# Field-pair products on one core: loads from the third block on issued by ScalarE into a queue of its own

## The chip, the cores and the metric

The kernel runs on one core of a Trainium2 chip. The metric is the time of one execution in microseconds (us). The kernel before took 1358.94 us, the median of 3 runs (1358.54 to 1361.59).

## The reference

```
proj = jnp.einsum('bfe,fde->bfd', inputs_A, W)              # A: (2048, 32, 64), W: (32, 64, 64)
p = proj[:, :, None, :] * inputs_B[:, None, :, :]           # (2048, 32, 32, 64)
return p.reshape(B_, F_ * F_, E_)                           # (2048, 1024, 64)
```

All is float32. Each field of A is multiplied by its own 64 x 64 matrix, and each of the 32 projected fields is then multiplied, element by element, with each of the 32 fields of B. The output has 536.9 MB, 16 times A and B together.

## The kernel before

The batch of 2048 is cut into 16 blocks of 128 rows, one row per partition. A block has 8 groups of 4 fields. For each group TensorE transposes the 4 fields of A (line 189, into `t_psum`), ScalarE copies them to SBUF (`a_t`, line 159), and TensorE projects them (line 201, into one of 4 PSUM buffers `proj`). VectorE then makes the products in 16 chunks of 2 fields a block (`CHUNKS`, line 248): one instruction multiplies 2 projected fields with all 32 fields of B and writes 128 x 4096 numbers into one of 8 slots of `products`. SyncE waits for the semaphore `multiplied` and issues the store of the chunk (line 118), 2 MB each, 16 KB to a partition. A slot is free again when its store has landed (`stored`, waited for in front of line 248).

A and B of a block, 1 MB each and 8 KB to a partition, go into one of two input slots (`a_in`, `b_in`; block n in slot n mod 2). SyncE loads blocks 0 and 1 at the start. After the 16 stores of block n it waits until TensorE has transposed the whole of A of block n (`a_transposed`), and issues the loads of block n + 2 into the same slot (lines 102 and 105, called from lines 122 to 124). So loads and stores stand in one queue, in the order of the code, and a load comes behind the stores that are still under way. TensorE waits for A of the next block (`a_loaded`) after it has transposed group 7 and before it projects it (line 212); VectorE waits for B (`b_loaded`) at a block's start (line 228).

How far the engines may run ahead is set by the buffers: TensorE projects group k only when the products of group k - 4 are multiplied (line 199), ScalarE copies group k when TensorE has transposed it and projected group k - 2 (lines 156 and 158). ScalarE does these copies and nothing else: 16 trips of 8 groups (function `trip`, two blocks a trip, lines 161 to 168).

Of the kernel before, what the change touches and what calls it, by code (L numbers as in the profile page):

```python
# [5 lines left out]
def bass_field_pair_products(nc: bass.Bass, A: bass.AP, B: bass.AP, W: bass.AP, out: bass.AP):  # L21
# [7 lines left out]
    IN_SLOTS = 2  # L29
    TRIPS = BLOCKS // IN_SLOTS  # L30
# [3 lines left out]
    GROUPS = F // GROUP  # L34
# [4 lines left out]
    CHUNKS = F // FIELDS  # L39
    GROUP_CHUNKS = GROUP // FIELDS  # L40
    OUT_SLOTS = 8
    CHUNK = FIELDS * FE

    a_dram = A.rearrange("(n p) f e -> n p (f e)", p=P)
    b_dram = B.rearrange("(n p) f e -> n p (f e)", p=P)
# [3 lines left out]
    with ExitStack() as ctx:  # L49
        def sb(name, shape):  # L50
            return ctx.enter_context(nc.sbuf_tensor(name, shape, fp32))
# [4 lines left out]
        def sem(name):  # L56
            return ctx.enter_context(nc.semaphore(name))
# [4 lines left out]
        a_in = sb("a_in", [P, IN_SLOTS, FE])  # L62
        b_in = sb("b_in", [P, IN_SLOTS, FE])
        a_t = sb("a_t", [E, 2, GROUP * P])
        products = sb("products", [P, OUT_SLOTS, CHUNK])

# [10 lines left out]
        a_loaded = [sem(f"a_loaded{s}") for s in range(IN_SLOTS)]  # L77
        b_loaded = [sem(f"b_loaded{s}") for s in range(IN_SLOTS)]
        w_transposed = sem("w_transposed")
        w_copied = sem("w_copied")  # L80
        a_transposed = sem("a_transposed")
        a_copied = sem("a_copied")
        projected = sem("projected")
        multiplied = sem("multiplied")
# [6 lines left out]
        @block.gpsimd  # L91
        def _(pool):

            nc.gpsimd.memset(ident[:], 0.0).then_inc(ident_zeroed, 1)  # L94
            pool.wait_ge(ident_zeroed, 1)
            nc.gpsimd.affine_select(out=ident[:], in_=ident[:], compare_op=ALU.not_equal, fill=1.0, base=0,  # L96
                                    pattern=[[-1, P]], channel_multiplier=1).then_inc(ident_ready, 1)

        @block.sync
        def _(sp):  # L100
            def load_a(n, s):
                sp.dma_start(a_in[:, s, :], a_dram[n, :, :]).then_inc(a_loaded[s], 16)

            def load_b(n, s):
                sp.dma_start(b_in[:, s, :], b_dram[n, :, :]).then_inc(b_loaded[s], 16)

            def trip(t, first_trip, prefetch):
                for s in range(IN_SLOTS):
                    n = t * IN_SLOTS + s
                    for c in range(CHUNKS):  # L110
                        e0 = 0
                        if first_trip and s == 0 and c == 0:
                            e0 = FE
                            sp.wait_ge(first_field_multiplied, 1)
                            sp.dma_start(out_dram[0, 0, :, 0:e0],
                                         products[:, 0, 0:e0]).then_inc(first_field_stored, 16)
                        sp.wait_ge(multiplied, n * CHUNKS + (c + 1))
                        sp.dma_start(out_dram[n, c, :, e0:CHUNK],  # L118
                                     products[:, c % OUT_SLOTS, e0:CHUNK]).then_inc(stored[c % OUT_SLOTS], 16)
                    if prefetch:  # L120

                        sp.wait_ge(a_transposed, n * GROUPS + GROUPS)
                        load_a(n + IN_SLOTS, s)
                        load_b(n + IN_SLOTS, s)

            g0, half = GROUP * E, FE // 2
            sp.dma_start(b_in[:, 0, 0:half], b_dram[0, :, 0:half]).then_inc(b_first_loaded, 16)  # L129
            sp.dma_start(w_in[:, 0:1, :], w_dram[:, 0:1, :]).then_inc(w_first_loaded, 16)  # L130
            sp.dma_start(a_in[:, 0, 0:g0], a_dram[0, :, 0:g0]).then_inc(a_first_loaded, 16)
            sp.dma_start(b_in[:, 0, half:FE], b_dram[0, :, half:FE]).then_inc(b_loaded[0], 16)
            sp.dma_start(w_in[:, 1:GROUPS, :], w_dram[:, 1:GROUPS, :]).then_inc(w_rest_loaded, 16)
            sp.dma_start(a_in[:, 0, g0:FE], a_dram[0, :, g0:FE]).then_inc(a_loaded[0], 16)
            for s in range(1, IN_SLOTS):
                load_a(s, s)
                load_b(s, s)
            trip(0, True, True)
            with sp.Fori(1, TRIPS - 1) as t:
                trip(t, False, True)  # L140
            trip(TRIPS - 1, False, False)
            sp.wait_ge(first_field_stored, 16)
            for s in range(OUT_SLOTS):
                sp.wait_ge(stored[s], 16 * (BLOCKS * CHUNKS // OUT_SLOTS))

        @block.scalar
        def _(act):
            def group(k, g, first):

                if first:  # L150
                    act.wait_ge(w_transposed, g + 1)
                    nc.scalar.copy(  # L152
                        w_t[:, g * GROUP:(g + 1) * GROUP, :].rearrange("e s (h r) -> e r s h", r=D_ROWS),
                        w_psum[g % 2][:, 0:GROUP * E].rearrange("e (r s h) -> e r s h", r=D_ROWS, s=GROUP),
                    ).then_inc(w_copied, 1)
                act.wait_ge(a_transposed, k + 1)
                if not first or g >= 2:
                    act.wait_ge(projected, k - 1)
                nc.scalar.copy(a_t[:, g % 2, :], t_psum[g % 2][:]).then_inc(a_copied, 1)  # L159

            def trip(t, first_trip):
                for s in range(IN_SLOTS):
                    for g in range(GROUPS):
                        group((t * IN_SLOTS + s) * GROUPS + g, g, first_trip and s == 0)

            trip(0, True)
            with act.Fori(1, TRIPS) as t:
                trip(t, False)

        @block.tensor  # L170
        def _(pe):
# [106 lines left out]
```

## Time and profile before

| | |
|---|---|
| median of 3 runs | 1358.94 us (1358.54 to 1361.59) |
| profiled execution, span | 1354.7 us |
| VectorE busy | 1129.5 us (83%) |
| TensorE busy (matmul) | 381.2 us (28%) |
| ScalarE busy | 78.5 us (6%) |
| DMA queue q1, share of 16 engines | 99.6% |
| moved | 571.07 MB, mean 422 GB/s |

The span goes from the first to the last instruction of the profiled execution; the runs' times also hold what lies around it. Busy shares are means over the span. The DMA share is that of all 16 DMA engines of the core. "Landing" is the time from a transfer's issue until its last byte is in place, its waiting in the queue included. "SPq" in a row is SyncE's queue of instructions.

### The profile page before, as it was taken

The page shows a single profiled execution, that of the slowest core. Times are in us where ns is not written, and L with a number is a line of the kernel's source. Part 1 is how long each engine was busy: PE and PEld are TensorE (multiplying, and loading weights), DVE is VectorE, ACT ScalarE, POOL GpSimd, SP SyncE. Part 2 cuts the span into 40 slices and gives each one's busy share as a digit, 9 for nine tenths or more (in the row PEclk, how much of TensorE's full clock was granted, in tenths as well). Part 3 has the DMA queues.
Part 4 walks back from the last instruction along what each step waited for, and adds up shares of the span by engine and source line. Part 5 has one row for each costly group of instructions (what it writes and reads, how often), then busy time and mean ns, then how long its engine had stood idle before and what let it go on. Part 6 is the DMA issues. An engine that isn't in the chain of part 4 may idle for free.

```text
span 1354.7 us, 5238 instructions
## 1 busy us (share of the span) xinstructions
PE 381.2 (28%) x1552; PEld 298.1 (22%) x1552; DVE 1129.5 (83%) x257; ACT 78.5 (6%) x137; POOL 0.7 (0%) x6
## 2 busy tenths in 40 slices
PE   6333322323223232232222322223222332223200
PEld 4222212212222122222222222222222222222200
DVE  7999979879798897988979789797897978979980
ACT  2100000000000000000000000000000000000000
POOL 0000000000000000000000000000000000000000
DMA  9999999999999999999999999999999999999996
GB/s 375 432 402 430 430 426 431 418 432 431 421 430 417 431 431 424 432 417 432 431 421 432 415 432 429 425 432 413 432 429 427 432 414 433 427 425 431 432 431 278
DMA packets 42968, 571.07 MB, mean 422 GB/s; under 512 B 4688, under 2 KB 5840, under 8 KB 6224
## 3 DMA queue, kind: packets, MB, share of 16 engines
q1 hardware_dynamic: 42960, 570.97, 99.6%
q8 instruction: 4, 0.07, 0.0%
q14 instruction: 4, 0.03, 0.0%
HBM read 34.08 MB, written 536.87 MB: 421 GB/s over the span
## 4 chain that ended last, share of the span: by engine, by line
DMA 77%; DVE 17%; issue 2%; PE 0%; SPq 0%; ACT 0%; DVEq 0%
DMA out_dram<-products 77%; DVE products L248 17%; DMA w_in<-in_L_rec_W_dram 0%; PE proj L201 0%; DVE products L246 0%; SPq L118 0%; PE t_psum L189 0%; PE w_psum L181 0%; ACT a_t L159 0%; SPq L129 0%; DVEq L233 0%; DVEq L236 0%
## 5 line engine op out<-in xcount | busy, mean ns | idle before, releaser
L248 DVE TENSOR_TENSOR products<-proj,b_in 128x4096 f32<-128x4096 f32 (+1 forms) x256 | 1127.3, 4415 | 180.3 <-DMA out_dram<-products 180.1
L201 PE MATMUL proj<-w_t,a_t 64*128 64x64 f32 x1024 | 250.7, 423 | 893.4 <-DVE products L248 889.0
L201 PEld LDWEIGHTS proj<-w_t,a_t 64*128 64x128 f32 x1024 | 227.6, 325 | 950.7 <-DVE products L248 758.4
L159 ACT COPY a_t<-t_psum 64x512 f32<-64x512 f32 x128 | 74.1, 579 | 1170.5 <-PE t_psum L189 1170.5
L189 PE MATMUL t_psum<-ident,a_in 128*64 128x128 f32 x512 | 135.7, 418 | 1.6 <-DMA a_in<-in_r_inputs_A_dram 1.6
L189 PEld LDWEIGHTS t_psum<-ident,a_in 128*64 128x64 f32 x512 | 69.0, 158 | 26.4 <-DMA a_in<-in_r_inputs_A_dram 2.0
L246 DVE TENSOR_TENSOR products<-proj,b_in 128x2048 f32<-128x2048 f32 x1 | 2.3, 2292 | 10.0 <-PE proj L201 10.0
L181 PE MATMUL w_psum<-ident,w_in 128*64 128x128 f32 x16 | 5.0, 417 | 6.8 <-DMA w_in<-in_L_rec_W_dram 6.8
L152 ACT COPY w_t<-w_psum 64x256 f32<-64x256 f32 x8 | 3.1, 384 | 25.1 <-PE w_psum L181 25.1
L181 PEld LDWEIGHTS w_psum<-ident,w_in 128*64 128x64 f32 x16 | 1.5, 142 | 7.6 <-issue 5.7
L152 ACT ACT_TABLE_LOAD x1 | 1.3, 1283 | 0.7 <-PEq L266 0.7
L96 POOL TENSOR_SCALAR_AFFINE_SELECT ident<-ident 128x128 f32<-128x128 f32 x1 | 0.3, 294 | 0.2 <-POOL ident L94 0.2
L94 POOL MEMSET ident<- 128x128 f32 x1 | 0.2, 205 | 0.3 <-POOLq L266 0.3
L266 POOL MEMSET const-bfloat16-1.0<- 128x1 bf16 x1 | 0.1, 102 | 0.0
L266 POOL MEMSET const-uint8-127<- 128x1 uint8 x1 | 0.1, 102 | 0.0
L266 POOL MEMSET const-float32-0.0<- 128x1 f32 x1 | 0.1, 99 | 0.2 <-issue 0.2
L266 POOL MEMSET const-float32-1.0<- 128x1 f32 x1 | 0.1, 99 | 0.0
## 6 DMA issues: line engine op xcount, KB each, us to landing
out_dram<-products SPq DMA_DIRECT2D x255, 2048.0 KB, 34.6
a_in<-in_r_inputs_A_dram SPq DMA_DIRECT2D x15, 1024.0 KB, 36.9
b_in<-in_r_inputs_B_dram SPq DMA_DIRECT2D x15, 1024.0 KB, 39.1
out_dram<-products SPq DMA_DIRECT2D x2, 1024.0 KB, 8.3
b_in<-in_r_inputs_B_dram SPq DMA_DIRECT2D x2, 512.0 KB, 5.1
a_in<-in_r_inputs_A_dram SPq DMA_DIRECT2D x1, 896.0 KB, 10.0
w_in<-in_L_rec_W_dram SPq DMA_DIRECT2D x1, 448.0 KB, 8.3
a_in<-in_r_inputs_A_dram SPq DMA_DIRECT2D x1, 128.0 KB, 4.3
```

The source lines that it names most:

```text
L94: nc.gpsimd.memset(ident[:], 0.0).then_inc(ident_zeroed, 1)
L96: nc.gpsimd.affine_select(out=ident[:], in_=ident[:], compare_op=ALU.not_equal, fill=1.0, base=0, pattern=[[-1, P]], channel_multiplier=1) ...
L152: nc.scalar.copy(w_t[:, g * GROUP:(g + 1) * GROUP, :].rearrange("e s (h r) -> e r s h", r=D_ROWS), w_psum[g % 2][:, 0:GROUP * E].rearrange ...
L159: nc.scalar.copy(a_t[:, g % 2, :], t_psum[g % 2][:]).then_inc(a_copied, 1)
L181: last = nc.tensor.transpose(w_psum[g % 2][:, r * P:(r + 1) * P], w_in[:, g, r * E:(r + 1) * E], ident[:])
L189: last = nc.tensor.transpose(t_psum[g % 2][:, q * P:(q + 1) * P], a_in[:, s, col:col + E], ident[:])
L201: last = nc.tensor.matmul(proj[g % PROJ_SLOTS][:, q * E:(q + 1) * E], a_t[:, g % 2, q * P:(q + 1) * P], w_t[:, g * GROUP + q, :], start=Tr ...
L246: nc.vector.tensor_tensor(o[:, 0:r0], p_chunk[:, 0:r0], b_all[:, 0:r0], ALU.mult).then_inc(first_field_multiplied, 1)
L248: nc.vector.tensor_tensor(o[:, r0:FIELDS], p_chunk[:, r0:FIELDS], b_all[:, r0:FIELDS], ALU.mult).then_inc(multiplied, 1)
L266: nc = _bacc.Bacc("TRN2", target_bir_lowering=False, num_devices=1)
```

## The change

SyncE issues no loads after block 1: its queue then holds only stores. ScalarE gets a function `load_next(n, s)`, called in block n after the copy of group 5 (`LOAD_GROUP`): it waits until all of block n - 1 is multiplied and issues A and B of block n + 1 into the slot that block n - 1 used. It does so in blocks 1 to 14. The loops of both engines are cut to fit: SyncE's needs no last trip of its own any more, ScalarE's now has one. Everything else is the same; the line numbers of the changed kernel are lower by 15 at the top, since blank lines are gone there.

```diff
--- before.py
+++ after.py
@@ -40,6 +25,7 @@
     GROUP_CHUNKS = GROUP // FIELDS
     OUT_SLOTS = 8
     CHUNK = FIELDS * FE
+    LOAD_GROUP = 5
 
     a_dram = A.rearrange("(n p) f e -> n p (f e)", p=P)
     b_dram = B.rearrange("(n p) f e -> n p (f e)", p=P)
@@ -104,7 +90,7 @@
             def load_b(n, s):
                 sp.dma_start(b_in[:, s, :], b_dram[n, :, :]).then_inc(b_loaded[s], 16)
 
-            def trip(t, first_trip, prefetch):
+            def trip(t, first_trip):
                 for s in range(IN_SLOTS):
                     n = t * IN_SLOTS + s
                     for c in range(CHUNKS):
@@ -117,12 +103,6 @@
                         sp.wait_ge(multiplied, n * CHUNKS + (c + 1))
                         sp.dma_start(out_dram[n, c, :, e0:CHUNK],
                                      products[:, c % OUT_SLOTS, e0:CHUNK]).then_inc(stored[c % OUT_SLOTS], 16)
-                    if prefetch:
-
-                        sp.wait_ge(a_transposed, n * GROUPS + GROUPS)
-                        load_a(n + IN_SLOTS, s)
-                        load_b(n + IN_SLOTS, s)
-
 
 
             g0, half = GROUP * E, FE // 2
@@ -135,10 +115,9 @@
             for s in range(1, IN_SLOTS):
                 load_a(s, s)
                 load_b(s, s)
-            trip(0, True, True)
-            with sp.Fori(1, TRIPS - 1) as t:
-                trip(t, False, True)
-            trip(TRIPS - 1, False, False)
+            trip(0, True)
+            with sp.Fori(1, TRIPS) as t:
+                trip(t, False)
             sp.wait_ge(first_field_stored, 16)
             for s in range(OUT_SLOTS):
                 sp.wait_ge(stored[s], 16 * (BLOCKS * CHUNKS // OUT_SLOTS))
@@ -158,14 +137,22 @@
                     act.wait_ge(projected, k - 1)
                 nc.scalar.copy(a_t[:, g % 2, :], t_psum[g % 2][:]).then_inc(a_copied, 1)
 
-            def trip(t, first_trip):
+            def load_next(n, s):
+                act.wait_ge(multiplied, n * CHUNKS)
+                act.dma_start(a_in[:, s, :], a_dram[n + 1, :, :]).then_inc(a_loaded[s], 16)
+                act.dma_start(b_in[:, s, :], b_dram[n + 1, :, :]).then_inc(b_loaded[s], 16)
+
+            def trip(t, first_trip, last_trip):
                 for s in range(IN_SLOTS):
                     for g in range(GROUPS):
                         group((t * IN_SLOTS + s) * GROUPS + g, g, first_trip and s == 0)
-
-            trip(0, True)
-            with act.Fori(1, TRIPS) as t:
-                trip(t, False)
+                        if g == LOAD_GROUP and not (first_trip and s == 0) and not (last_trip and s == IN_SLOTS - 1):
+                            load_next(t * IN_SLOTS + s, (s + 1) % IN_SLOTS)
+
+            trip(0, True, False)
+            with act.Fori(1, TRIPS - 1) as t:
+                trip(t, False, False)
+            trip(TRIPS - 1, False, True)
 
         @block.tensor
         def _(pe):
```

What stands on SyncE inside its loop, at the end of a trip's first block and the start of the second, before (names: `out_dram` is the output, `products` the slots, `a_in` and `b_in` the input slots):

```order
L118 DMA out_dram<-products 128x4096
L122 ISA
L102 ISA [waits a_transposed]
L102 DMA a_in<-in_r_inputs_A_dram 128x2048
L105 DMA b_in<-in_r_inputs_B_dram 128x2048
L117 ISA
L118 ISA [waits multiplied]
L118 DMA out_dram<-products 128x4096
```

and at the same place in the changed kernel (line 104 is line 118 of before):

```order
L104 DMA out_dram<-products 128x4096
L103 ISA
L104 ISA [waits multiplied]
L104 DMA out_dram<-products 128x4096
L103 REGISTER_ALU
```

The two loads and the wait for `a_transposed` are gone; the next block's first store follows the last one.

On ScalarE inside its loop, the copies of groups 4 to 7 of a trip's first block, before:

```order
L159 COPY a_t<-t_psum 64x512 [waits projected,a_transposed]
L156 REGISTER_ALU
L159 COPY a_t<-t_psum 64x512 [waits projected,a_transposed]
L156 REGISTER_ALU
L159 COPY a_t<-t_psum 64x512 [waits projected,a_transposed]
L156 REGISTER_ALU
L159 COPY a_t<-t_psum 64x512 [waits projected,a_transposed]
```

and in the changed kernel (line 138 is line 159 of before; lines 142 and 143 are the loads):

```order
L138 COPY a_t<-t_psum 64x512 [waits projected,a_transposed]
L135 REGISTER_ALU
L138 COPY a_t<-t_psum 64x512 [waits projected,a_transposed]
L141 REGISTER_ALU
L142 ISA [waits multiplied]
L142 DMA a_in<-in_r_inputs_A_dram 128x2048
L143 DMA b_in<-in_r_inputs_B_dram 128x2048
L135 REGISTER_ALU
L138 COPY a_t<-t_psum 64x512 [waits projected,a_transposed]
L135 REGISTER_ALU
L138 COPY a_t<-t_psum 64x512 [waits projected,a_transposed]
```

Between the copies of groups 5 and 6 now stand a wait for `multiplied` and the two loads.

## Rows read from the trace of the kernel before

**Rows 1.** The page: busy time, slices of the span, DMA queue, bytes.

```profile
PE 381.2 (28%) x1552; PEld 298.1 (22%) x1552; DVE 1129.5 (83%) x257; ACT 78.5 (6%) x137; POOL 0.7 (0%) x6
...
DMA  9999999999999999999999999999999999999996
GB/s 375 432 402 430 430 426 431 418 432 431 421 430 417 431 431 424 432 417 432 431 421 432 415 432 429 425 432 413 432 429 427 432 414 433 427 425 431 432 431 278
...
q1 hardware_dynamic: 42960, 570.97, 99.6%
...
HBM read 34.08 MB, written 536.87 MB: 421 GB/s over the span
```

**Rows 2.** Chain that ended last; waits: engine, line, releaser, us, times, longest.

```profile
DMA 77%; DVE 17%; issue 2%; PE 0%; SPq 0%; ACT 0%; DVEq 0%
...
DVE products L248 <- DMA out_dram<-products: 180.1, 219, 6.6
...
DVE products L246 <- PE proj L201: 10.0, 1, 10.0
```

**Rows 3.** Timeline of VectorE: start us, duration us, instruction, idle before it.

```profile
680.16 4.42 DVE L248 TENSOR_TENSOR products<-proj,b_in 128x4096 f32<-128x4096 f32 x1 [0.51 <-DMA out_dram<-products]
685.83 4.42 DVE L248 TENSOR_TENSOR products<-proj,b_in 128x4096 f32<-128x4096 f32 x1 [1.25 <-DMA out_dram<-products]
696.56 4.42 DVE L248 TENSOR_TENSOR products<-proj,b_in 128x4096 f32<-128x4096 f32 x1 [6.30 <-DMA out_dram<-products]
701.42 4.42 DVE L248 TENSOR_TENSOR products<-proj,b_in 128x4096 f32<-128x4096 f32 x1 [0.44 <-DMA out_dram<-products]
706.34 4.42 DVE L248 TENSOR_TENSOR products<-proj,b_in 128x4096 f32<-128x4096 f32 x1 [0.50 <-DMA out_dram<-products]
...
764.69 4.42 DVE L248 TENSOR_TENSOR products<-proj,b_in 128x4096 f32<-128x4096 f32 x1 [0.48 <-DMA out_dram<-products]
```

**Rows 4.** Windows: stretch, us, busy of each engine, PEclk, DMA share, GB/s.

```profile
230.94:1158.07 927.13, 260.02 (x1057) 203.10 (x1057) 778.76 (x177) 50.97 (x88) 0.00 (x0) 1.00 1.01 426
671.00:701.00 30.00, 7.76 (x33) 5.82 (x32) 21.48 (x5) 1.74 (x3) 0.00 (x0) 1.00 1.01 421
701.00:731.00 30.00, 8.87 (x36) 6.92 (x36) 26.97 (x7) 1.74 (x3) 0.00 (x0) 1.00 1.01 431
```

**Rows 5.** Timeline of SyncE's queue: start us, duration us, issues.

```profile
79.90 1.25 SPq L102 DMA_DIRECT2D a_in<-in_r_inputs_A_dram  x1
...
230.94 0.96 SPq L102 DMA_DIRECT2D a_in<-in_r_inputs_A_dram  x1
...
651.13 0.83 SPq L102 DMA_DIRECT2D a_in<-in_r_inputs_A_dram  x1
652.06 1.03 SPq L105 DMA_DIRECT2D b_in<-in_r_inputs_B_dram  x1
655.39 80.11 SPq L118 DMA_DIRECT2D out_dram<-products  x16
...
1158.07 0.96 SPq L102 DMA_DIRECT2D a_in<-in_r_inputs_A_dram  x1
...
1162.18 158.04 SPq L118 DMA_DIRECT2D out_dram<-products  x32
```

**Rows 6.** Windows of 5 us at the end (columns as in rows 4).

```profile
1335.00:1340.00 5.00, 0.00 (x0) 0.00 (x0) 0.00 (x0) 0.00 (x0) 0.00 (x0) 1.00 0.88 374
1340.00:1345.00 5.00, 0.00 (x0) 0.00 (x0) 0.00 (x0) 0.00 (x0) 0.00 (x0) 1.00 0.34 147
1345.00:1350.00 5.00, 0.00 (x0) 0.00 (x0) 0.00 (x0) 0.00 (x0) 0.00 (x0) 1.00 0.24 102
1350.00:1355.00 5.00, 0.00 (x0) 0.00 (x0) 0.00 (x0) 0.00 (x0) 0.00 (x0) 1.00 0.11 46
```

**Rows 7.** Timeline of ScalarE and TensorE in the block from 655.39 us.

```profile
653.39 0.58 ACT L159 COPY a_t<-t_psum 64x512 f32<-64x512 f32 x1 [9.13 <-PE t_psum L189]
663.12 0.58 ACT L159 COPY a_t<-t_psum 64x512 f32<-64x512 f32 x1 [9.15 <-PE t_psum L189]
672.88 0.58 ACT L159 COPY a_t<-t_psum 64x512 f32<-64x512 f32 x1 [9.19 <-PE t_psum L189]
682.70 0.58 ACT L159 COPY a_t<-t_psum 64x512 f32<-64x512 f32 x1 [9.23 <-PE t_psum L189]
...
690.31 1.97 PE L201 MATMUL proj<-w_t,a_t 64*128 64x64 f32 x8 [7.65 <-DVE products L248]
```

**Rows 8.** The page: DMA issues, xcount, KB each, us to landing.

```profile
out_dram<-products SPq DMA_DIRECT2D x255, 2048.0 KB, 34.6
a_in<-in_r_inputs_A_dram SPq DMA_DIRECT2D x15, 1024.0 KB, 36.9
b_in<-in_r_inputs_B_dram SPq DMA_DIRECT2D x15, 1024.0 KB, 39.1
...
a_in<-in_r_inputs_A_dram SPq DMA_DIRECT2D x1, 896.0 KB, 10.0
...
a_in<-in_r_inputs_A_dram SPq DMA_DIRECT2D x1, 128.0 KB, 4.3
```

## The prediction

> **What bounds the kernel now.** I read the page's first lines, then the chain of waits, then what the vector engine waits for, then its timeline around one load, and last the DMA share in chosen windows. The busy line shows VectorE at 83% and everything else far below, while the DMA slices read 9 from start to end and queue q1 takes 99.6% of the 16 engines' time [rows 1]. The chain puts 77% on the stores, and the multiplies of line 248 wait 219 times for a store, 180.1 us in total; the one long wait for a projection is at the start [rows 2]. So the span is bytes over rate on the 16 DMA engines, and no compute engine matters while its work stays ahead. The bytes (536.87 MB written, 34.08 MB read) do not change. What can change is the rate, and how evenly the 16 engines carry the work.
>
> The rate in a stretch without loads: multiplies start at 701.42 and 764.69 us with 13 steps between, 4.867 us each, and a store of 2.097 MB in 4.867 us is 431 GB/s, which is what the window 701 to 731 moved [rows 3, 4]. The multiply waits for the engine that finishes a store last, the window counts all engines; the two agree, so in such a stretch all engines go at one pace.
>
> With a load in the stretch they don't. From 680.16 to 696.56 us two multiplies and one pair of loads (2.097 MB, as much as a store) go through: 16.40 us, less two steps of 4.867 is 6.67 for the pair, where 4.87 would do [rows 3]. Over many blocks: loads of line 102 are issued at 230.94 and 1158.07 us, 11 blocks apart, so a block takes 84.28 us [rows 5]. Seventeen units (16 stores and a pair of loads) at 4.867 are 82.74. **Each block loses 1.54 us with its pair of loads.**
>
> Part of this is common to all engines and part is the slowest one's own. The window over those 11 blocks moved 426 GB/s, 395.0 MB in 927.13 us, where 11 blocks hold 11 x 17 x 2.097 = 392.2 MB [rows 4]. The other engines were thus 2.8 MB further on at its end than at its start, 6.5 us at 431 GB/s, 0.59 us a block (0.5 to 0.7 for the rounding of 426). So 0.95 us is lost by the mean engine and 0.59 more by the last. The tail shows the same lead: over the last 20 us the share is 0.88, 0.34, 0.24, 0.11, an idle sum of 5 x (0.12 + 0.66 + 0.76 + 0.89) = 12.2 us per engine, while a queue of stores was still to be finished by a few engines [rows 6]. That is 14 x 0.59 = 8.3 built at the loads in question and some 3 us from the start and the last microsecond.
>
> **The change part by part.** The edit removes 28 loads (14 pairs, for blocks 2 to 15) and 14 waits from SyncE. They cost there 0.74 to 1.26 us of issue each, about 2 us a pair, and the next store is issued 2.3 us after them, when its multiply ends (653.1 against 655.39) [rows 5]. Worth nothing: the store wasn't ready. The SyncE order shows that after the change a store follows a store at the block's end, and 8 stores remain the most that can be in flight, since the 8 product slots are the same.
>
> It adds the same 28 loads to ScalarE, after the copy of group 5, with a wait for `multiplied` at 16 times the block. PE runs ahead of VectorE by a little over three groups: in the block whose stores begin at 655.39 us the copies of groups 4 to 7 start at 653.39, 663.12, 672.88 and 682.70 us [rows 7]. Group 5 is copied after the block's second multiply, so the wait is already met (the block before is multiplied in full) and costs nothing. Two issues of about 1 us each [rows 5] stand before the copy of group 6, which ScalarE begins after 9.19 us of idleness [rows 7]: covered, and if it weren't, only a PE that is three groups early would be late. In the first block and the last there is no load, so 14 pairs remain.
>
> The pair is now issued at about 663.7 us of that block instead of 651.13, and one block ahead of its use instead of two. Who waits for it: PE, before it projects group 7, which in this block begins at 690.31 us [rows 7], 26 us later, and which VectorE wants only for its 15th multiply (about 730 us); and VectorE at the next block's first multiply, some 76 us later. Queued behind the stores the loads land after 36.9 and 39.1 us [rows 8]. In a queue of their own, if rows are taken in turn, 16 load rows of 8 KB per engine go between 16 store rows of 16 KB: three units of 4.867, 14.6 us, so landing at about 679. No wait there. Stores lose this time and get it back after; VectorE has 0.45 us of slack per step only, but its finished stores (7 in flight, 34.6 us from issue to landing [rows 8]) keep all engines fed.
>
> So the whole effect lies in how the DMA engines go through the pair: today in one piece, each engine at the time its own backlog reaches it; afterwards, row by row between stores, all engines at the same time. The trace before has no such mixture, so it is bounded. From below: no loss at all, -1.54 us a block, 14 x 1.54 = 21.6 us. From above: every one of the 16 load rows per engine loses what today a whole pair loses to the mean engine (0.95 us), 15.2 us a block, (15.2 - 1.54) x 14 = 191 us slower. The value I take is nearer the lower end: for the stretch of 671 to 701 us, in which engines that load and engines that store already work side by side, the rate is 421 against 431 GB/s [rows 4], 0.70 us of 30, so mixing as such is cheap; and what the last engine loses beyond the mean depends on it coming to its loads later than the others, which a separate queue ends. I keep the common 0.95 us and drop the 0.59: 14 x 0.59 = 8.3 us. The profiled execution spans 1354.7 us; the median of the runs is 1358.94, 4.2 above it. 1354.7 - 8.3 + 4.2 = **1350.6 us**.
>
> A rule speaks against this gain. In this trace all transfers of the kernel stand in one hardware queue, and it fills the engines to 99.6% [rows 1]. The Trainium skill, DMA: Bandwidth & Descriptors, Rules for kernel authors, says that spreading transfers over issuing engines gives no bandwidth, since all run on the same 16 and interleave. By that rule the sum is 1358.9; the trace agrees in so far as there is no idle engine to win except the tail of 12.2 us. The same page (Queues, rings and completion order) says that an engine takes turns between its queues packet by packet, which is the interleaving I assumed; no row here shows two queues under load.
>
> **The rivals.**
> No difference. The loss belongs to loads as such: the last engine keeps its 0.59 us in a separate queue too. For it: the loss comes back in every one of 11 blocks, whatever the backlog. Against it: the engines agree to 0.1% in stretches without loads. Time 1358.9, within 2.7.
>
> Switching costs (the one on the slow side). Today an engine turns from stores to loads and back once a block; afterwards up to 16 times within some 15 us. If part of the 1.54 us is paid at the turn rather than on the bytes, it multiplies. The place is the data path of each DMA engine; the wait would show as more idle time before the multiplies of line 248. It decides from 1.54 / 16 = 0.096 us a turn, a sixth of a store row (4.867 / 8 = 0.61 us). At 0.2 us a turn, a third of a row, it is 3.2 us a block, (3.2 - 1.54) x 14 = +23, 1382 us. For it: the loss shows only where a load lies between stores (421 against 431 GB/s [rows 4]), and a pair has as many bytes per engine as a store. Against it: every engine makes the same turns, yet 0.59 of the 1.54 us falls on the last ones alone, so not all of it is the price of a turn.
>
> Starved loads. If the second queue were served only when the first is empty, the loads would land only after VectorE has stopped at the next block and the stores have drained: then up to 4 us until the load lands (the one of 128 KB took 4.3 [rows 8]) and a multiply of 4.42 [rows 3] are uncovered, some 8 us a block, 14 x 8 = +112, 1471 us. Against it: nothing in the profile suggests an order of rank; a small chance.
>
> The change takes the loss away in full: 1354.7 - 21.6 + 4.2 = 1337.3, the fast end of my own case.
>
> **How the numbers follow.** Faster by this mechanism, from 1337 to about 1356: 0.48. No difference: 0.19. Switching costs: 0.30, half of it under 1382. Starved: 0.03. What a measurement can tell here is 0.2%, 2.7 us. Faster gets the first case and a little of the second, 0.5; same 0.18; slower 0.32. The range goes from 1336 to 1382, leaving some 0.18 above and next to nothing below; the likeliest case alone would be 1337 to 1356.
>
> **What would show each step.** In the profile after, loads should stand under ScalarE's queue with about 15 us to landing instead of 37 (20 or less: taken in turn; over 60: starved). The block period, from the issues, should be 83.7 us against 84.28; 82.7 says that no loss is left, 86 that turns cost. The last 20 us should show a steeper end (idle sum about 4 us instead of 12.2) if the engines stay together; the same 12 us with the same period is the rival of no difference. Multiply-to-multiply in a load-free stretch should stay at 4.867 us; if it moves, something else is at work. I would be wrong in the main if the tail shrinks and the period grows, for then the mean engine pays for the evenness.

## The result and the profile after

The changed kernel takes 1347.48 us, the median of 4 runs (1346.81 to 1348.18), against 1358.74 us for the kernel before beside it (1356.14 to 1361.59). The ratio is 0.9919, with a 95% interval of 0.9901 to 0.9937: 11.3 us or 0.8% faster. The profiled execution spans 1345.2 us, 9.5 us less than before.

The page of the changed kernel: busy time, slices of the span, and the DMA queues (packets, MB, share of 16 engines), to be held against [rows 1]:

```profile
PE 381.3 (28%) x1552; PEld 297.9 (22%) x1552; DVE 1129.4 (84%) x257; ACT 78.6 (6%) x137; POOL 0.7 (0%) x6
...
DMA  9999999999999999999999999999999999999999
GB/s 371 427 418 428 428 428 429 424 432 421 432 431 419 432 418 429 431 421 432 419 432 430 421 431 421 430 433 419 431 419 431 431 419 431 421 431 431 428 427 396
...
q1 hardware_dynamic: 38928, 541.61, 95.1%
q10 hardware_dynamic: 4032, 29.36, 5.2%
```

Compute is the same to 0.2 us. Slices with a load still dip, to 418 to 424 GB/s where they went down to 402 and 413. The loads have a queue of their own, q10. The last slice is the one that differs: 396 GB/s where it was 278. The multiply's wait for stores is 10.4 us shorter than in [rows 2] (us in total, times, longest), about what the span fell by:

```profile
DVE products L235 <- DMA out_dram<-products: 169.7, 219, 3.2
```

Its timeline around one pair of loads, as [rows 3] (start us, duration, idle before):

```profile
603.17 4.42 DVE L235 TENSOR_TENSOR products<-proj,b_in 128x4096 f32<-128x4096 f32 x1 [0.38 <-DMA out_dram<-products]
...
661.52 4.42 DVE L235 TENSOR_TENSOR products<-proj,b_in 128x4096 f32<-128x4096 f32 x1 [0.37 <-DMA out_dram<-products]
668.45 4.42 DVE L235 TENSOR_TENSOR products<-proj,b_in 128x4096 f32<-128x4096 f32 x1 [2.51 <-DMA out_dram<-products]
675.77 4.42 DVE L235 TENSOR_TENSOR products<-proj,b_in 128x4096 f32<-128x4096 f32 x1 [2.89 <-DMA out_dram<-products]
682.01 4.42 DVE L235 TENSOR_TENSOR products<-proj,b_in 128x4096 f32<-128x4096 f32 x1 [1.81 <-DMA out_dram<-products]
686.79 4.42 DVE L235 TENSOR_TENSOR products<-proj,b_in 128x4096 f32<-128x4096 f32 x1 [0.36 <-DMA out_dram<-products]
```

In one piece the pair made one wait of 6.30 us and one of 1.25; now three steps are stretched to 6.93, 7.32 and 6.24 us, with waits under 3. The step without loads is (661.52 - 603.17) / 12 = 4.862 us, as before. Where the loads are issued (ScalarE's timeline; compare [rows 5, 7]):

```profile
241.57 0.34 ACTq L142 DMA_DIRECT2D a_in<-in_r_inputs_A_dram  x1
...
659.27 0.58 ACT L138 COPY a_t<-t_psum 64x512 f32<-64x512 f32 x1 [9.15 <-PE t_psum L176]
659.49 0.34 ACTq L142 DMA_DIRECT2D a_in<-in_r_inputs_A_dram  x1
659.93 1.20 ACTq L143 DMA_DIRECT2D b_in<-in_r_inputs_B_dram  x1
668.99 0.58 ACT L138 COPY a_t<-t_psum 64x512 f32<-64x512 f32 x1 [9.13 <-PE t_psum L176]
...
1161.07 0.35 ACTq L142 DMA_DIRECT2D a_in<-in_r_inputs_A_dram  x1
```

The copy of group 6 comes after 9.13 us of idleness, as before the change: the two issues, 0.34 and 1.20 us, are covered. The period, the time of a block read from issues 11 blocks apart, is (1161.07 - 241.57) / 11 = 83.59 us against 84.28. DMA windows over those blocks and at the end, as [rows 4, 6]:

```profile
241.57:1161.07 919.50, 259.97 (x1056) 203.13 (x1056) 778.60 (x177) 50.84 (x89) 0.00 (x0) 1.00 1.01 427
1330.00:1335.00 5.00, 0.00 (x0) 0.00 (x0) 0.00 (x0) 0.00 (x0) 0.00 (x0) 1.00 1.01 429
1335.00:1340.00 5.00, 0.00 (x0) 0.00 (x0) 0.00 (x0) 0.00 (x0) 0.00 (x0) 1.00 1.01 429
1340.00:1345.20 5.20, 0.00 (x0) 0.00 (x0) 0.00 (x0) 0.00 (x0) 0.00 (x0) 1.00 0.52 221
```

All engines together are no faster than before, 427 against 426 GB/s, but the tail is a wall: full load to 1340, then an idle sum of 2.5 us, where 12.2 were lost over 20 us. Landing times, as [rows 8]:

```profile
out_dram<-products SPq DMA_DIRECT2D x255, 2048.0 KB, 34.9
a_in<-in_r_inputs_A_dram ACTq DMA_DIRECT2D x14, 1024.0 KB, 12.8
b_in<-in_r_inputs_B_dram ACTq DMA_DIRECT2D x14, 1024.0 KB, 19.8
```

### The profile page after: what moved, and what is told of

The parts are those of the page before. It is cut to its first block, busy times and chain, and to the rows that moved or that the text cites. A ratio compares the mean times of both kernels' runs of the same rounds, so it can differ in the third digit from the quotient of the medians.

```text
span 1345.2 us, 5318 instructions
## 1 busy us (share of the span) xinstructions
PE 381.3 (28%) x1552; PEld 297.9 (22%) x1552; DVE 1129.4 (84%) x257; ACT 78.6 (6%) x137; POOL 0.7 (0%) x6
## 4 chain that ended last, share of the span: by engine, by line
DMA 77%; DVE 17%; issue 3%; PE 0%; SPq 0%; ACT 0%; DVEq 0%
DMA out_dram<-products 77%; DVE products L235 17%; DMA a_in<-in_r_inputs_A_dram 0%; DVE products L233 0%; PE proj L188 0%; SPq L104 0%; PE t_psum L176 0%; ACT a_t L138 0%; SPq L110 0%; SPq L109 0%; DVEq L239 0%; DVEq L220 0%; DVEq L223 0%
## 6 DMA issues: line engine op xcount, KB each, us to landing
a_in<-in_r_inputs_A_dram ACTq DMA_DIRECT2D x14, 1024.0 KB, 12.8
b_in<-in_r_inputs_B_dram ACTq DMA_DIRECT2D x14, 1024.0 KB, 19.8
```

## The experiments

All times are medians, ratios are against the kernel before on the same chip. "Idle at the end" is the mean DMA engine's idle time over the last 45 us of the span, 45 x (1 - share of the window); it says how far the engines have drifted apart. In the window rows the last two numbers are the share and GB/s. "Lead" is a direct measure of the same: the trace records 16 increments of the semaphore for each store, read here as one from each of the 16 DMA engines, and the lead is the time from the first increment of the last store to its last one. Both are of one execution each. The diffs below are excerpts: declarations and loop bounds that follow from them are left out. For the two kernels themselves, before and then after:

```profile
1309.70:1354.70 45.00, 0.00 (x0) 0.00 (x0) 9.27 (x3) 0.00 (x0) 0.00 (x0) 1.00 0.74 316
```

```profile
1300.20:1345.20 45.00, 0.00 (x0) 0.00 (x0) 8.85 (x2) 0.00 (x0) 0.00 (x0) 1.00 0.95 404
```

11.7 us idle before, 2.3 after; a lead of 15.1 us before, 2.0 after. The whole series:

| kernel | us | ratio (95%) | idle at the end | lead |
|---|---|---|---|---|
| before | 1358.74 | 1 | 11.7 | 15.1 |
| after | 1347.48 | 0.9919 (0.9901 to 0.9937) | 2.3 | 2.0 |
| e1 SyncE's queue, mid-block | 1358.73 | 1.0007 (0.9997 to 1.0016) | 14.0 | 17.1 |
| e2 own queue, at the old place | 1346.62 | 0.9915 (0.9898 to 0.9931) | 1.8 | 1.7 |
| e3 A own queue, B SyncE's | 1360.49 | 1.0018 (1.0009 to 1.0028) | 14.9 | 18.7 |
| e4 no loads after block 1 | 1276.30 | 0.9394 (0.9378 to 0.9409) | 1.8 | 1.3 |
| e5 third load, own queue | 1381.24 | 1.0170 (1.0153 to 1.0187) | 2.7 | 4.2 |
| e6 third load, SyncE's queue | 1388.79 | 1.0222 (1.0205 to 1.0239) | 9.0 | 11.4 |
| e7 A and B apart, SyncE's queue | 1371.45 | 1.0089 (1.0067 to 1.0111) | 16.7 | 27.2 |
| e8 A and B apart, own queue | 1347.03 | 0.9914 (0.9898 to 0.9931) | 4.5 | 5.6 |
| e9 two blocks at once | 1352.17 | 0.9952 (0.9935 to 0.9968) | 5.0 | 4.4 |
| e10 after, four product slots | 1347.97 | 0.9924 (0.9907 to 0.9940) | 2.3 | 1.9 |
| e11 rows of 4 KB, own queue | 1346.43 | 0.9909 (0.9892 to 0.9925) | 5.9 | 6.7 |
| e12 before, four product slots | 1358.07 | 0.9994 (0.9985 to 1.0004) | 7.7 | 7.6 |

### Queue or place: e1 and e2

The change does two things, another queue and another place in the block. e1 keeps the place and takes the queue away: `load_next` isn't called, and in `trip` of SyncE, behind the store of line 104, stands (with a last trip of its own):

```diff
+                        if c == 1 and not (first_trip and s == 0) and not (last_trip and s == IN_SLOTS - 1):
+                            load_a(n + 1, (s + 1) % IN_SLOTS)
+                            load_b(n + 1, (s + 1) % IN_SLOTS)
```

> The changed kernel with its loads given back to SyncE's queue, but at the changed kernel's place: after the second store of a block, one block ahead. Theory S (the gain comes from the separate queue: in one queue each DMA engine meets the loads at the end of its own backlog, the engines drift apart by 0.6 us a block, and the last one sets the end): back to the kernel before, span about 1355, block period 84.2 to 84.4, landing near 38 us, idle sum of the last 20 us near 12. Theory P (the gain comes from the later place in the block, in the queue's order of stores): span near 1345, period 83.6, short tail. A value between, near 1350, would split the gain.

e2 keeps the queue and takes the place away:

```diff
-    LOAD_GROUP = 5
+    LOAD_GROUP = 4
```

> The changed kernel with the loads issued one group earlier (after the copy of group 4), which is within 3 us of the place at which the kernel before issued them, still in ScalarE's queue. Theory S: as the changed kernel, 1347 within 2, period 83.6. Theory P: the gain is lost, about 1356 to 1358.

e1 gives the kernel before back, 1358.73 us. Two issues of A, nine blocks apart (SyncE's timeline), and its last 45 us:

```profile
409.66 1.00 SPq L88 DMA_DIRECT2D a_in<-in_r_inputs_A_dram  x1
...
1170.10 1.12 SPq L88 DMA_DIRECT2D a_in<-in_r_inputs_A_dram  x1
```

```profile
1312.40:1357.40 45.00, 0.00 (x0) 0.00 (x0) 9.22 (x3) 0.00 (x0) 0.00 (x0) 1.00 0.69 295
```

The period is (1170.10 - 409.66) / 9 = 84.49 us and the tail is long. e2, two issues seven blocks apart and its tail:

```profile
565.29 0.34 ACTq L142 DMA_DIRECT2D a_in<-in_r_inputs_A_dram  x1
...
1150.73 0.35 ACTq L142 DMA_DIRECT2D a_in<-in_r_inputs_A_dram  x1
```

```profile
1299.40:1344.40 45.00, 0.00 (x0) 0.00 (x0) 9.16 (x3) 0.00 (x0) 0.00 (x0) 1.00 0.96 408
```

The period is (1150.73 - 565.29) / 7 = 83.63 us, and the whole takes 1346.62. The place is worth nothing, the queue everything.

### Half the change: e3

```diff
 in load_next, ScalarE:
-                act.dma_start(b_in[:, s, :], b_dram[n + 1, :, :]).then_inc(b_loaded[s], 16)
 in trip, SyncE, after the 16 stores:
+                    if not last_trip:
+                        load_b(n + IN_SLOTS, s)
```

> A from ScalarE's queue as in the changed kernel, B from SyncE's queue at the block's end, two blocks ahead, as in the kernel before. Theory S, if the drift goes with the bytes loaded in the stores' queue: half of the gain, about 1352 to 1353, tail idle sum 6 to 8. If the drift goes with the turn from stores to loads and back in that queue, whatever its size: as before, 1357 to 1359, tail near 12. If the drift needs both loads one after the other: as the changed kernel, 1347.

```profile
1314.50:1359.50 45.00, 0.00 (x0) 0.00 (x0) 9.29 (x3) 0.00 (x0) 0.00 (x0) 1.00 0.67 285
```

Not half the gain but none: 1360.49, even 0.2% over the kernel before, and the longest tail so far. One load left in the stores' queue is enough, so the price isn't one of bytes. What is left the same is the turn: once a block the stores' queue changes from stores to loads and back.

### The loads by themselves: e4

The calls of `load_next` are gone, and the waits for loads take the first ones for all. From block 2 on it computes with the inputs of blocks 0 and 1, so it is a measure and not a candidate:

```diff
-                            pe.wait_ge(a_loaded[(s + 1) % IN_SLOTS], (t + (s + 1) // IN_SLOTS) * 16 + 16)
+                            pe.wait_ge(a_loaded[(s + 1) % IN_SLOTS], 16)
-                    dve.wait_ge(b_loaded[s], t * 16 + 16)
+                    dve.wait_ge(b_loaded[s], 16)
```

> The changed kernel without the 28 loads after block 1 (the later blocks compute with the inputs of blocks 0 and 1). It gives the price of the loads by themselves. With a step of 4.867 us a block takes 77.9, so 14 x (83.59 - 77.87) = 80 us less than the changed kernel: span near 1265, time near 1267. Theory S: no load, no drift, so the last 20 us have an idle sum under 4 us. If the engines drift apart by themselves at stores, the tail is long here too, and the step longer than 4.867.

```profile
1229.50:1274.50 45.00, 0.00 (x0) 0.00 (x0) 9.30 (x3) 0.00 (x0) 0.00 (x0) 1.00 0.96 409
```

The engines do not drift apart without loads. But the span is 1274.5 us and not 1265: the step is longer. VectorE's timeline of e4, two multiplies 22 steps apart:

```profile
566.40 4.42 DVE L233 TENSOR_TENSOR products<-proj,b_in 128x4096 f32<-128x4096 f32 x1 [0.41 <-DMA out_dram<-products]
...
674.48 4.42 DVE L233 TENSOR_TENSOR products<-proj,b_in 128x4096 f32<-128x4096 f32 x1 [0.43 <-DMA out_dram<-products]
```

(674.48 - 566.40) / 22 = 4.913 us. So the yardstick of 4.867, on which I had built the loss per pair, isn't the rate of a long run of stores, which is 2.097 MB in 4.913 us, 427 GB/s. Measured against e4, a pair in its own queue costs (1345.2 - 1274.5) / 14 = 5.05 us, a pair in the stores' queue (1354.7 - 1274.5) / 14 = 5.73; its bytes at 427 GB/s are 4.91. In the own queue loads are nearly free of extra cost. The increments say the same of the mean engine: from the 41st store to the 217th it takes 78.58 us a block in e4 and 83.57 after the change, 4.99 more.

### Bytes or turns: e5 to e8

e5 and e6 add a third load of 1 MB a block into a buffer `spare`, in either queue:

```diff
 e5, in load_next:
+                if not (isinstance(n, int) and n == 1):
+                    act.wait_ge(spare_loaded, (n - 1) * 16)
+                act.dma_start(spare[:], a_dram[n, :, :]).then_inc(spare_loaded, 16)
 e6, after load_b(n + IN_SLOTS, s):
+                        if not (isinstance(n, int) and n == 0):
+                            sp.wait_ge(spare_loaded, n * 16)
+                        sp.dma_start(spare[:], a_dram[n, :, :]).then_inc(spare_loaded, 16)
```

> The changed kernel with a third load of 1 MB per block from ScalarE's queue, into a buffer that nothing reads: 14 loads more. In this queue a pair costs 83.59 - 16 x 4.867 = 5.72 us a block. If its price goes with the bytes (theory B), half as much again is 2.86 us a block, +40 us: about 1387, the tail still short. If what is lost beyond the bytes (0.85 us of the 5.72) is a fixed price per block (theory T, the turn), it is 2.43 us a block, +34: about 1381.

> The kernel before with the same third load, behind B in SyncE's queue. A pair costs 6.41 us a block there. Theory B (the loss of 1.54 and the drift of 0.59 go with the loaded bytes): +3.2 us a block, +45: about 1403, idle sum of the tail near 17. Theory T (they belong to the turn from stores to loads and back, once a block): +2.43 a block, +34: about 1392, tail near 12.

Spans grow by 32.9 us (e5) and 30.9 us (e6), 2.35 and 2.21 us a load, and 1.05 MB at 427 GB/s is 2.46. More bytes at the same turn cost no more than their transfer, in both queues, and in SyncE's the tail even shrinks, as does the lead (11.4 against 15.1 us):

```profile
1340.60:1385.60 45.00, 0.00 (x0) 0.00 (x0) 9.20 (x3) 0.00 (x0) 0.00 (x0) 1.00 0.80 343
```

e7 takes the pair of the kernel before apart, so that the stores' queue turns twice a block:

```diff
+                        if prefetch and c == 10:
+                            sp.wait_ge(a_transposed, n * GROUPS + GROUPS)
+                            load_a(n + IN_SLOTS, s)
                     if prefetch:
-                        sp.wait_ge(a_transposed, n * GROUPS + GROUPS)
-                        load_a(n + IN_SLOTS, s)
                         load_b(n + IN_SLOTS, s)
```

> The kernel before with its pair taken apart in SyncE's queue: A is issued after the 11th store of a block, B after the 16th, so two turns a block with half the bytes each. Theory B: as before, 1358 within 3, tail near 12. Theory T: the loss of 1.54 us doubles, +21, about 1380; if only the last engine's own part (0.59) doubles, about 1366, tail near 20.

```profile
1321.50:1366.50 45.00, 0.00 (x0) 0.00 (x0) 9.19 (x3) 0.00 (x0) 0.00 (x0) 1.00 0.63 271
```

12.4 us slower than before with the same bytes, and 16.7 us idle at the end. Its nine runs lie between 1361 and 1374 us. That is the turn: a second one costs about as much as taking the first one away gains (11.3). Here the mean engine loses too: by the increments it takes 84.16 us a block where it took 83.63, and the last one 85.25 where it took 84.29. e8 does the same to the changed kernel (A after group 1, B after group 5):

```diff
+                        if g == 1 and not (first_trip and s == 0) and not (last_trip and s == IN_SLOTS - 1):
+                            n, s1 = t * IN_SLOTS + s, (s + 1) % IN_SLOTS
+                            act.dma_start(a_in[:, s1, :], a_dram[n + 1, :, :]).then_inc(a_loaded[s1], 16)
```

> The changed kernel with its pair taken apart in ScalarE's queue: A is issued after the copy of group 1, B after that of group 5. The same rows are mixed in with the stores, in two shorter stretches. Both theories: as the changed kernel, 1347 within 2. Faster than 1345 would mean that the loss beside loads (0.85 us) grows with the length of the stretch, and that a better version lies this way; slower than 1350 that each stretch has a fixed price in this queue too.

1347.03 us: in the own queue the number of stretches does not matter to the time, though the lead is 5.6 us and not 2.0.

### Looking for more: e9, e10, e11

e10 is the changed kernel with `OUT_SLOTS = 4`; e9 adds `IN_SLOTS = 4` and, in every second block, loads two blocks at a time:

```diff
+                for d in range(2):
+                    s1 = (s + d) % IN_SLOTS
+                    act.dma_start(a_in[:, s1, :], a_dram[n + 1 + d, :, :]).then_inc(a_loaded[s1], 16)
+                    act.dma_start(b_in[:, s1, :], b_dram[n + 1 + d, :, :]).then_inc(b_loaded[s1], 16)
```

> The changed kernel with four product slots instead of eight, nothing else. The engines stay within 1 to 3 us of each other in it, so three stores in flight (14.6 us of work) should feed them all: 1347 within 2. If the eight slots are needed: slower by more than 3.

> The changed kernel with four input slots and, for the room, four product slots: every second block ScalarE issues the loads of the next two blocks, 4 MB in one stretch, 7 stretches instead of 14. If the 0.85 us lost at a pair in the own queue is a fixed price of a stretch (theory T, as the third load says), 7 x 0.85 = 6 us less: about 1341. If it goes with the rows mixed in, as the changed kernel, 1347. If three stores in flight are too few, slower than 1350, and so must the run with four product slots alone be.

Four product slots do no harm (1347.97). e9 takes 1352.17, not 1341. Two of its issues, five pairs of blocks apart (ScalarE), and two multiplies 15 steps apart in a stretch without loads (VectorE):

```profile
260.26 0.33 ACTq L143 DMA_DIRECT2D a_in<-in_r_inputs_A_dram  x1
...
1103.04 0.35 ACTq L143 DMA_DIRECT2D a_in<-in_r_inputs_A_dram  x1
```

```profile
694.54 4.42 DVE L236 TENSOR_TENSOR products<-proj,b_in 128x4096 f32<-128x4096 f32 x1 [0.45 <-DMA out_dram<-products]
...
768.22 4.42 DVE L236 TENSOR_TENSOR products<-proj,b_in 128x4096 f32<-128x4096 f32 x1 [0.48 <-DMA out_dram<-products]
```

A period of (1103.04 - 260.26) / 10 = 84.28 us a block, and a step of 4.912 us as in e4. So the 6 us that I expected rested on the wrong yardstick too. But that e9 is slower than e10 isn't the price of its longer stretches. At two places without a load under way SyncE, whose trip is now four blocks long, issues no store for 12 us. The first one (SyncE's queue, VectorE, and a window):

```profile
672.04 0.33 SPq L104 DMA_DIRECT2D out_dram<-products  x1
...
684.21 0.93 SPq L104 DMA_DIRECT2D out_dram<-products  x2
```

```profile
672.29 4.42 DVE L236 TENSOR_TENSOR products<-proj,b_in 128x4096 f32<-128x4096 f32 x1 [0.44 <-DMA out_dram<-products]
```

```profile
680.00:685.00 5.00, 2.17 (x10) 2.02 (x11) 3.58 (x2) 0.00 (x0) 0.00 (x0) 1.00 0.58 247
```

The product is ready at 676.71 us and its store is issued 7.5 us later; with four slots the DMA engines run out of stores and stand idle for 5 x (1 - 0.58) = 2.1 us. The same comes back at 1009.20 us, one trip later (the next issue at 1021.97, the share 0.77 and 0.53 in the windows of 1015 to 1025). By the landings of the stores, a pair of blocks with such a gap takes 2 us more than one without, and two of them are about the 4.2 us between e9 and e10. What holds SyncE up there isn't shown.

e11 cuts each load in two by columns, and waits for 32 instead of 16 a block:

```diff
+                for h in range(2):
+                    lo, hi = h * FE // 2, (h + 1) * FE // 2
+                    act.dma_start(a_in[:, s, lo:hi], a_dram[n + 1, :, lo:hi]).then_inc(a_loaded[s], 16)
 (and the same for b_in)
```

> The changed kernel with each load cut in two by columns: rows of 4 KB, 32 instead of 16 per engine and block, same bytes, same queue. If an engine pays for each change from a store row to a load row, the 0.85 us a block becomes 1.7: +12, about 1359. If the price is one of a stretch as a whole (theory T): 1347 to 1350.

1346.43 us, so twice as many load rows, half as long, between the store rows cost no more, although the lead goes up to 6.7 us. Two multiplies ten steps apart in a stretch without loads, and two issues eleven blocks apart:

```profile
528.95 4.42 DVE L239 TENSOR_TENSOR products<-proj,b_in 128x4096 f32<-128x4096 f32 x1 [0.49 <-DMA out_dram<-products]
...
578.10 4.42 DVE L239 TENSOR_TENSOR products<-proj,b_in 128x4096 f32<-128x4096 f32 x1 [0.50 <-DMA out_dram<-products]
```

```profile
241.44 1.65 ACTq L144 DMA_DIRECT2D a_in<-in_r_inputs_A_dram  x2
...
1161.14 1.67 ACTq L144 DMA_DIRECT2D a_in<-in_r_inputs_A_dram  x2
```

The step is 4.915 us here and 4.862 in the changed kernel, the period (1161.14 - 241.44) / 11 = 83.61 and 83.59: what the stores gain per step in the one they lose beside the loads. Nor does the step belong to the kernel. e10 goes from one to the other within a run; twelve steps of it early and late:

```profile
366.62 4.42 DVE L235 TENSOR_TENSOR products<-proj,b_in 128x4096 f32<-128x4096 f32 x1 [1.81 <-DMA out_dram<-products]
...
424.98 4.42 DVE L235 TENSOR_TENSOR products<-proj,b_in 128x4096 f32<-128x4096 f32 x1 [0.52 <-DMA out_dram<-products]
...
1119.04 4.42 DVE L235 TENSOR_TENSOR products<-proj,b_in 128x4096 f32<-128x4096 f32 x1 [1.77 <-DMA out_dram<-products]
...
1177.91 4.42 DVE L235 TENSOR_TENSOR products<-proj,b_in 128x4096 f32<-128x4096 f32 x1 [0.51 <-DMA out_dram<-products]
```

58.36 / 12 = 4.863 us, then 58.87 / 12 = 4.906, while a block takes 83.6 to 83.7 us at either. No run with an own queue beats the changed kernel by more than its noise.

### Is it the lead that hurts? e12

The kernel before with `OUT_SLOTS = 4`, which bounds how far the first engines can be ahead.

> The kernel before with four product slots. The first engines can then be at most three stores, 14.6 us, ahead of the last, and must wait there. Theory S: the last engine's own pace sets the end, and that it loses 0.6 us a block more does not depend on how far the others are: 1358 within 3. If the others' lead only came from their having work to take, and the last engine lost time to them, a bound on the lead would make it faster than 1355.

```profile
1312.70:1357.70 45.00, 0.00 (x0) 0.00 (x0) 26.86 (x7) 0.00 (x0) 0.00 (x0) 1.00 0.83 353
```

1358.07 us, ratio 0.9994, with 7.7 us idle at the end instead of 11.7, and a lead of at most 9.2 us at any store where it went up to 15.3: holding the first engines back changes nothing. The last engine's pace sets the end, whatever the others do.

## Why the prediction was right, and where it was off

The forecast was 1350.6 us, a gain of 8.1; measured were 1347.48 and a gain of 11.3. The parts:

**DMA-bound, compute doesn't matter.** Right: compute is unchanged, and the wait for stores fell by 10.4 us, the span by 9.5.

**Issue, waits and order.** Right. ScalarE's issues are covered, no new wait appeared, the loads land after 12.8 and 19.8 us where I had 14.6 for the pair. The second is later than I had it, and nothing waits for it.

**The last engine's own part.** This is the step that carried the forecast, and it holds: the period fell by 0.69 us where I had 0.59 (14 x 0.69 = 9.7; the span fell by 9.5), while all engines together stayed at 426 to 427 GB/s and the tail went from 12.2 to 2.5 us. The increments show it directly. In us a block, from the 41st store to the 217th, the first of the 16 engines (whichever it is), their mean and the last took 83.37, 83.63 and 84.29 before, and 83.56, 83.57 and 83.60 after. The mean engine gains 0.06 us, the last one 0.69. Its part was thus 84.29 - 83.63 = 0.66 us before the change; my 0.59 came from a rate rounded to 426. Before, the lead grows in steps at the loads, from 2 to 15.3 us, and stands still between them and in the last two blocks, which have none. e1, e2 and e12 show that it is the queue and the last engine's pace. It isn't the evenness as such: in e8 and e11 the lead goes to 5.6 and 6.7 us in the own queue and the time stays. Why I took it to work, each engine coming to its loads at the end of its own backlog, is argued and not shown; what is shown is that it goes with the turns in the stores' queue (e3, e6, e7) and not with the bytes.

**The rest of the 11.3.** The gain in the runs is 1.8 us larger than between the profiled executions. I had put 4.2 us between span and median; for the changed kernel it is 2.3. In other runs of the kernel before the two are also about 2 apart (1359.67 and 1357.9 us in one), so the profiled execution, with its span of 1354.7, was one of the faster ones: the kernel before scatters over 5.5 us, the changed one over 1.4. I should have taken the offset with that scatter as a doubt of 2 us. That the scatter goes with the drift is likely (e7, with the most drift, scatters most) and not shown.

**The common loss of 0.95 us a block.** The step that failed, though it cost the forecast nothing, since I left it in place. I called it a price of loads, with 4.867 us a unit as the base. e4 shows that stores alone take 4.91 in the long run; against that base the mean engine loses next to nothing at a pair, 0.08 us after the change (4.99 against 4.91). With the bytes alone on top of e4 the span would be 1274.5 + 14 x 4.91 = 1343.2 us, 2.0 below the changed kernel's. So the fast end of my own case, 1337, was not to be had, and neither was e9's 1341.

**Rivals.** Switching costs: in the own queue the times show none (e8, e11). They exist in the stores' queue, where I had looked for them least: e7 pays 12.4 us for 14 more turns, 0.9 us each, about half of it on the mean engine. Starved loads: 12.8 us to landing rules it out. No difference: ruled out by the interval.

**The rule.** The Trainium skill, DMA: Bandwidth & Descriptors, Rules for kernel authors, says that issuing from several engines wins no bandwidth. The trace agrees as far as bandwidth goes, 426 against 427 GB/s in the middle of the two kernels; the gain is in how evenly the 16 engines finish, on which the rule is silent. That an engine serves its queues in turn, as the Trainium skill has it on the same page (Queues, rings and completion order), fits the landing times of 12.8 and 19.8 us.

## What to carry to other kernels

Where, as here, stores fill the DMA engines and wait in a deep queue, try the loads in another engine's queue; the places in the block that were tried (after, e2, e8) made no difference. Look at the DMA share over the last microseconds: a share that decays over 20 us instead of ending at once says that some of the 16 engines are behind. The idle time in it hints at what is to be gained, no more: 11.7 us for a gain of 11.3 in the kernel before, but 16.7 in e7, which is 24.4 slower than e8, and 5.9 in e11, which has nothing to gain. And take the base rate from a kernel that does only the one thing, not from a short stretch of a mixed one.

## What the runs showed of the hardware

- Loads between stores in one queue set the DMA engines apart, by the number of turns and not by bytes: idle at the end 11.7 us with one pair a block, 16.7 with the pair in two places, 9.0 with three loads in one place, 1.8 without loads. The lead of the first engine over the last, from the stores' semaphore increments, is 15.1, 27.2, 11.4 and 1.3 us in the same four.
- The same loads from a second queue set the engines apart less, idle at the end 2.3 us in one stretch and 4.5 in two, 2.3 in rows of 8 KB and 5.9 in rows of 4, all at the same time within the noise, and cost 5.05 us a pair against 4.91 for the bytes at 427 GB/s.
- A store of 2 MB in a stretch of stores takes either about 4.86 us (after, 431 GB/s) or about 4.91 us (e4, e9, e11; 427 GB/s) with the same code around it, and e10 goes from 4.863 to 4.906 us within one run. Blocks with the shorter step lose more beside their loads; the time of a block is the same within 0.1 us (83.59 and 83.61 us for after and e11). What decides between the two is open.
- With four product slots a gap of 12 us between two store issues (e9) leaves the DMA engines idle: a share of 0.58 over 5 us.
